# A spectral mix layer on 8 cores: SyncE issues the spills of two blocks behind the chunk loads of two units, and the mix weights one unit earlier

### What does this kernel compute?

```python
b, c, h, w = x.shape                       # 4, 512, 128, 128
Z = jnp.fft.rfft2(x, axes=(-2, -1), norm='ortho')
...
hr, hi = _complex_linear(Zr, Zi, w1_real, w1_imag, b1_real, b1_imag)   # 8 groups of 64 channels
hr = jax.nn.gelu(hr, approximate=False)
hi = jax.nn.gelu(hi, approximate=False)
yr, yi = _complex_linear(hr, hi, w2_real, w2_imag, b2_real, b2_imag)
yr = _softshrink(yr, LAM)
yi = _softshrink(yi, LAM)
mask = jnp.zeros((Hf, Wf), dtype=bool).at[:m1, :m2].set(True)[None, :, :, None, None]   # 64 x 33 modes
Zr_out = jnp.where(mask, yr, Zr)
Zi_out = jnp.where(mask, yi, Zi)
...
y = jnp.fft.irfft2(Zr_out + 1j * Zi_out, s=(h, w), axes=(-2, -1), norm='ortho')
y = jnp.einsum('oc,bchw->bohw', fuse_w, y)
return x + y
```

### What was edited?

SyncE no longer spills blocks 0 and 1 at their i1 jobs. The table SPILL_BEHIND names for each spill job the s1 job behind whose chunk load it is issued: for block 0, behind jobs 5 and 7 of unit 3 and jobs 1 and 3 of unit 4; for block 1, behind jobs 5 and 7 of unit 5 and jobs 1 and 3 of unit 6. Block 2 is spilled at its i1 jobs as before. The load of the mix weights (fuse_raw, 1 MB) moves from behind chunk 16 (job 1 of unit 3) to behind chunk 13 (job 3 of unit 2). No other engine's program changes.

```diff
--- before.py
+++ after.py
@@ -124,6 +124,10 @@
             steps.insert(place, (name, job[1], job[2]))
     return steps
 
+
+
+
+SPILL_BEHIND = {(2 * cb + 3 + n // 2, (5, 7, 1, 3)[n]): (cb, n) for cb in range(FIRST - 1) for n in range(I1_JOBS)}
 
 DVE_STEPS = with_later("l2", "v", lambda job: 0 if job[2] == LAST else 3)
 ACT_STEPS = with_later("i2", "u", lambda job: 0 if job[1] >= FIRST else 2)
@@ -312,9 +316,12 @@
                         load_tile(n - UNITS * CHUNKS)
                     if n == 2 * CHUNKS:
                         sp.dma_start(mlp_w[:, 1:CB, :, :], mlp[:, 1:CB, :, :]).then_inc(later_w_in, 16)
-                    if n == 4 * CHUNKS:
+                    if n == 3 * CHUNKS + 1:
                         sp.dma_start(fuse_raw[:, :, :], fuse_t.rearrange("(k c) o -> c k o", c=P)).then_inc(fuse_in, 16)
-                elif stage == "i1" and u_or_cb < FIRST:
+                    if (u_or_cb, j) in SPILL_BEHIND:
+                        cb, spill_job = SPILL_BEHIND[u_or_cb, j]
+                        spill_modes(cb, spill_job, range(HO), spilled[spill_job % EB])
+                elif stage == "i1" and u_or_cb == FIRST - 1:
                     spill_modes(u_or_cb, j, range(HO), spilled[j % EB])
                 elif (stage, j, u_or_cb) == ("s2", 1, LAST - 1):
```

### What does the profiler show before the change?

How to read it: one execution, slowest core, us unless ns; L and a number is a source line. 1 busy time by engine, 2 the same in 40 slices (tenths; PEclk the granted TensorE clock), 3 DMA queues, 4 the chain that set the end, 5 groups by cost and what they waited for, 6 DMA issues and landing times.

```text
span 465.2 us, 11537 instructions; the slowest of 8 cores (455.8 to 465.2 us)
## 1 busy us (share of the span) xinstructions
PE 438.0 (94%) x4816; PEld 366.5 (79%) x4816; DVE 302.0 (65%) x589; ACT 163.5 (35%) x272; POOL 132.4 (28%) x101
## 2 busy tenths in 40 slices
PE   3899999979999899999799799999999999999997
PEld 3887988768896798868566688888888888888885
DVE  0354757545566575757887687777777777777762
ACT  1456463724646455474522212121121212121210
POOL 0001514012040350502210443343434343343430
PEclk9999999979999999999989899999999999999999
DMA  7998354995459848597605689977777778773213
GB/s 203 332 312 292 144 188 164 340 274 187 179 178 315 309 175 267 139 327 295 189 30 177 226 270 331 278 223 225 216 242 253 251 250 268 241 242 151 90 56 125
DMA packets 49842, 104.13 MB, mean 224 GB/s; under 512 B 3072, under 2 KB 36096, under 8 KB 41856
## 3 DMA queue, kind: packets, MB, share of 16 engines
q1 hardware_dynamic: 49792, 103.40, 67.9%
HBM read 69.83 MB, written 33.55 MB: 222 GB/s over the span
## 4 chain that ended last, share of the span: by engine, by line
PE 88%; DVE 6%; issue 3%; DMA 2%; ACT 1%; SPq 0%; DVEq 0%
PE ps L430 14%; PE ps L409 12%; PE ps L407 12%; PE ps L408 12%; PE ps L467 7%; PE ps L460 6%; PE ps L401 6%; PE ps L478 5%; PE ps L441 3%; PE ps L442 3%; PE ps L443 3%; PE ps L451 2%; DMA xbuf<-xw 1%; DVE q L645 1%; DVE modes L635 1%
## 5 line engine op out<-in xcount | busy, mean ns | idle before, releaser
L407 PE MATMUL ps<-u_hi,fuse_hi 128*128 128x512 f32 x256 | 102.1, 399 | 0.6 <-DVE ot_even L676 0.6
L409 PE MATMUL ps<-u_hi,fuse_lo 128*128 128x512 f32 x256 | 101.9, 398 | 0.0
L408 PE MATMUL ps<-u_lo,fuse_hi 128*128 128x512 f32 x256 | 101.6, 397 | 0.0
L700 POOL TENSOR_TENSOR q<-q,q_cut 128x704 f32<-128x704 f32 x21 | 37.7, 1797 | 154.9 <-DVE q_cut L648 154.9
L430 PE MATMUL ps<-cst,xbuf 128*64 128x66 f32 x2048 | 68.1, 228 | 12.2 <-DMA xbuf<-xw 8.0
L629 DVE TENSOR_TENSOR Y_lo<-ps,Y_hi 128x528 fp32r<-128x528 f32 x64 | 45.2, 707 | 52.7 <-ACT Y_hi L534 52.0
L430 PEld LDWEIGHTS ps<-cst,xbuf 128*64 128x64 f32 x2048 | 65.0, 143 | 16.5 <-issue 16.0
L721 POOL TENSOR_TENSOR u_lo<-u_odd,u_hi 128x512 fp32r<-128x512 f32 x32 | 41.3, 1290 | 79.0 <-ACT u_hi L523 79.0
L721 POOL TENSOR_TENSOR u_lo<-fuse_raw,u_hi 128x512 fp32r<-128x512 f32 x32 | 41.3, 1290 | 63.7 <-ACT u_hi L523 63.7
L534 ACT ACTIVATE Y_hi<-ps 128x528 fp32r<-128x528 f32 x64 | 39.1, 612 | 54.6 <-PE ps L430 54.6
L409 PEld LDWEIGHTS ps<-u_hi,fuse_lo 128*128 128x128 f32 x256 | 48.3, 189 | 11.7
(11 more groups left out here) (42 smaller groups left out, 566.7 us busy)
## 6 DMA issues: line engine op xcount, KB each, us to landing
xbuf<-xw SPq DMA_DIRECT2D x31, 1024.0 KB, 7.5
et<-spill SPq DMA_DIRECT2D x64, 256.0 KB, 5.8
xbuf<-xp SPq DMA_DIRECT2D x16, 1024.0 KB, 10.0
out<-ot_even SPq DMA_DIRECT2D x8, 1024.0 KB, 8.0
spill<-E_hi SPq DMA_DIRECT2D x14, 512.0 KB, 4.4
spill<-E_lo SPq DMA_DIRECT2D x14, 512.0 KB, 5.7
out<-ot_odd SPq DMA_DIRECT2D x7, 1024.0 KB, 7.8
xbuf<-xw SPq DMA_DIRECT2D x2, 512.0 KB, 7.1
```

The costliest lines, as they stand in the source:

```text
L407: mm(mix_out(o), w_hi, u_hi[m % 2][:, k, :], start=(k == 0), stop=False)
L408: mm(mix_out(o), w_hi, u_lo[m % 2][:, k, :], start=False, stop=False)
L409: return mm(mix_out(o), w_lo, u_hi[m % 2][:, k, :], start=False, stop=(k == CB - 1))
```

### What were the times without the change?

| what | value |
|---|---|
| time, median of 2 runs | 466.05 us (465.25 to 466.85) |
| the profiled execution | 466.98 us, span 465.2 us on core 4 |
| spans of cores 0 to 7 | 461.6, 456.8, 457.8, 462.7, 465.2, 458.9, 455.8, 460.5 us |
| mean granted clock of cores 0 to 7 | 0.991, 0.996, 0.996, 0.989, 0.984, 0.995, 0.996, 0.992 |
| TensorE busy | 438.0 us (94%) |
| VectorE, ScalarE, GpSimd busy | 302.0, 163.5, 132.4 us |
| queue q1, share of 16 DMA engines | 103.40 MB, 67.9% |
| SyncE's issues in unit 3, core 4 | mix weights at 78.07 us; spills at 82.52, 83.85, 87.02, 88.35, 91.95, 93.28, 108.77 and 110.10 us |
| SyncE's first four loads of spilled modes | from 172.48 us |

### What did the forecast say?

Where the change acts, TensorE was taken as the bound. Pause and slower clock, 3.11 + 1.07 + 1.24 = 5.4 us on the slowest core, 4 to 5 expected to show: 466.05 - 4.5 = 461.5 us, range 457.5 to 467.0.

### What happened to the run time?

Change in run time: +0.9%.

The changed kernel takes 471.35 us (median, 469.19 to 482.90) against 466.29 us before; the ratio is 1.009, with a 95% interval of 1.0067 to 1.0113. It is slower by 0.9%, where a gain of 1% was forecast. (Both medians still hold executions in which some cores ran at a lower clock; the ratio, and the times given with the experiments, leave these out, and by it the change costs about 4 us and not 5.)

What follows compares the result with a forecast made beforehand.

Steps and rivals of the forecast that it cites:

- the pause in the crowded unit: In the unit after the quiet one, TensorE stops 3.11 us mid s1 job; taken for its instructions arriving late.
- the pause would go: On the cores that have the pause, it and the clock drop go; 4 to 5 of 5.4 us expected to show.
- the spills then go on in the next, quiet unit at no price: Spills follow the last two chunks into the next, quiet unit; bytes, TensorE's waits and its order stay.
- the move of 1 MB of weights into a unit that had been busy for all 24.00 us costs nothing: Mix weights go into the quiet unit, 52 to 76 us, DMA engines at 0.52; no cost was named.
- The strongest way to the other side: Late spills add 2 MB before early inverse loads (168 to 193 us); fetch stalls, 3 us and clock: about 467.5, or 471.
- The limit is the core that has no pause: The core without such a pause, 455.8 us of span, is the limit; others without it stand up to 3 us above.

### Why was the prediction wrong?

The forecast was 461.5 us, a gain of 1%; the measured ratio is 1.009, a loss of 0.9%. The main cause: each late spill job is issued right behind a chunk load, so that more data is on its way at the moments at which TensorE's next instructions have to come in through the same DMA engines, and TensorE stops until they have landed. Moving the mix weights alone gained 0.8% (ratio 0.9922). With the spills of block 0 late as well, that gain was gone (0.9999), and with those of block 1 late on top of it the kernel stood at 1.0090, so the late spills cost 0.8% and 0.9%. Issued apart from the chunks, the same bytes of block 0 in the same units gave 0.9944. At the place in TensorE's program near 111 us, 1.5 to 3.0 MB were on their way with block 0's spills behind the chunks, and all eight cores paused there; with the spills issued apart it was 1.0 MB, and none did.

- *That the pause in the crowded unit was TensorE's own instructions arriving late, and not a wait for data.* Right. With ten more matmul records at the start of TensorE's program the pauses moved ten records earlier: from ahead of the last 13 records of a group to ahead of the last 23, and from 30 to 40. And all 195 pauses of 0.7 us and more that ended on no wait between 25 and 215 us, over the traces of eight kernels, ended 1.15 to 1.62 us after a 16 KB transfer of instructions had landed.
- *That the pause would go when the mix weights and three spills were taken out of the way of that fetch.* It went, but the spills did not have to move. With the weights alone moved, and all spills where they had been, the pauses at 99 us fell from 11.7 us over the eight cores to 2.2, the mean stretch from the first transpose job of unit 2 to that of unit 3 fell from 31.79 to 29.32 us, and the kernel gained 0.8%. The forecast gave 4.5 us to the full change; the weights alone brought 0.0078 x 466 = 3.6 us of it.
- *That the spills then go on in the next, quiet unit at no price.* This is the step that failed: the sum of the forecast has no term for the late spills. The quiet unit was quiet in its mean, with a DMA share of 0.53 from 110 to 136 us on the slowest core, and from that the forecast took that it had room. But its room was not where the spills were put. Two of its chunks are issued 4.2 us apart, each spill job was issued right behind one, and TensorE fetches in that unit too, every 250 records or so. On the slowest core TensorE stopped for 2.09 us at 110.47 us and for 2.65 us at 126.05, and behind the second pause the granted clock was 0.57. Over the eight cores the pauses at these two places grew from 3.8 to 19.9 us. The stretch from the first transpose job of unit 3 to that of unit 4 went from 25.15 to 27.69 us, and the stretch before it, which holds the pause at 110.47 us, gave back only 1.55 us, where it gave 2.47 with the weights alone. In time this price is 0.8%, some 3.6 us, and on the mean core 461.9 - 458.4 = 3.5 us.
- *That the move of 1 MB of weights into a unit that had been busy for all 24.00 us costs nothing.* A smaller miss. The stretch from the first transpose job of unit 1 to that of unit 2 grew from 25.20 to 26.00 us, and four cores show a new pause of 0.5 to 1.2 us at 69 us.
- *The strongest way to the other side: the early loads wait for the last late spill, and a fetch stalls there, 467.5 us.* The early loads are the first four loads of spilled modes. The mechanism came, and its price was not short: the forecast put 5.4 us on it, and with the spills of block 1 late on top of those of block 0 the time grew by 0.9%, 4.2 us (2.1 us on the mean core). The early loads went out at 185.56 us on the slowest core, against 172.48 before, five cores got a new pause of 1.3 to 2.2 us near 193 us, and the stretch from unit 5 to 6 grew by 1.89 us. With the early loads held up and no spill late, the same pause came on seven cores, but the stretch grew by only 0.64 us and the time by 0.2%, so the held-up loads are the smaller part of block 1's price. This way fell short of the measured loss because it took block 1 as the only price and left out that of block 0 in the quiet unit.
- *The limit is the core that has no pause, 455.8 us.* It was no property of that core. It had none at 99 us before; in the changed kernel it paused for 1.74 us there, for 1.95 us at 125 us and for 1.61 us near 195 us, and stood at 465.0 us.

What isn't settled: when a fetch is asked for, and so how long it waits before its transfer starts; the trace shows only the transfer itself, of mostly about 1 us. Nor is it settled how block 1's price divides between its spills and the loads that they hold up, and spacing was not tried for it. The Trainium skill, in "DMA: Bandwidth & Descriptors" (section Queues, rings and completion order), says that a DMA engine takes turns between its queues, a packet at a time, so a refill need not wait for all that stands in the data queue. The trace agrees so far: the instructions landed at 127.32 us on core 1, ahead of half a spill job that had been issued at 114.42 us and landed at 128.8. How the turns were taken, and so how a backlog delays a fetch by enough for a pause of up to 6.13 us, no run here shows.

### What carries over to other kernels?

In this kernel TensorE's instructions came through the same 16 DMA engines as the data (39 transfers of 16.4 KB), so a transfer that nobody waits for can still stop TensorE. Look for "issue" pauses in the middle of a group of equal matmuls, at the same record on several cores. A narrow window of the DMA view then shows whether an instruction transfer landed just before the pause ended. What such a kernel needs is short bursts, not a low mean: before moving a transfer into a unit with a low DMA share, see what is issued within a few us of its new place, and put it into a gap of the queue rather than behind another large transfer. And move one thing at a time: here one line of the change was worth 0.8%, and the rest took it away and as much again. The lowest time of all had the kernel that moved the weights and left every spill alone, 0.9922 of the time before.

### What did the runs show of the hardware that was not expected?

- The places at which TensorE can run out of instructions are fixed in its program, about 250 records of matmuls and weight loads apart. Of these places a crowded queue picks those that pause: the pauses of all kernels stood at the same few, with 0 to 6.13 us.
- The end of such a pause can be told from the trace: TensorE went on 1.15 to 1.62 us after a 16 KB instruction transfer had landed, in 195 of 195 pauses of 0.7 us and more.
- A pause can be dearer than its length. Behind the pause of 2.65 us the granted clock was 0.57, and 30 records took 1.78 us where they take 1.15; behind one of 2.09 us, 16 us earlier on the same core, it stayed at 1.00. Before the change, 43 records took 2.35 us where 44 take 1.28, at a granted clock of 0.50, which is the lower of the two levels, 1.2 GHz instead of 2.4.
- Taking a hold-up away at one fetch can bring out another. With the early loads held up, the pauses at 180 us went (4.9 us over four cores with the weights alone) and those at 193 us came (11.8 us over seven cores).
